# One transformer block with routed experts: tokens laid out by attention group, and Q, K and V from high and low parts

### What is the reference?

```python
h = concatenate([einsum('bnf,fd->bnd', patches, W), txt], axis=1)        # 64 x 228 x 192
# attention on layernorm(h): 12 heads of 16, P = 4 groups, A = 8 shared tokens
qkv = (x @ Wqkv).reshape(B, N, 3, H, hd)
aux = broadcast_to(t[:, None, :A].transpose(0, 1, 3, 2, 4), (B, P, H, A, hd))
img = t[:, A:].reshape(B, inner, P, H, hd).transpose(0, 2, 3, 1, 4)      # t is q, k, v; inner = 55
attn = softmax(einsum('bphqd,bphkd->bphqk', qf, kf))
out = einsum('bphqk,bphkd->bphqd', attn, vf)
aux_out = out[:, :, :A].mean(axis=1)
h = h + (concatenate([aux_out, img_out], axis=1) @ Wproj + bproj)
# mixture of experts on layernorm(h): 8 experts, 2 for each token, and a shared one
scores = sigmoid(x @ router_w.T); idx = top_k(scores + balance_bias, 2)
out = h + relu(x @ w_fc)**2 @ w_proj + sum_k weight_k * (relu(x @ w1[e_k])**2 @ w2[e_k])
```

### What was edited?

- The embedding works on chunks of two positions of all 64 images and stores their rows into a buffer of 256 rows an image, ordered by two halves, in each of which every row of 128 partitions pairs two groups; the eight shared tokens are stored four times. Text rows and padding are copied into it by DMA at the start.
- An image is now a tile of 128 partitions by two rows, already in group order, so that the copies that sorted columns go. Rows that are copies or padding are sent to dump rows in the routing scatter.
- Channels are split 128 + 64 and heads 8 + 4, instead of 96 + 96 and two halves by groups.
- The transposed tokens are split into a high and a low part in fp32r; K, Q and V are five one-pass matmuls for each output tile (the two parts of the last 64 channels share one operand).
- The first layer norm is applied on ScalarE instead of GpSimd, which computes the shift.
- The orders of all engines in a step change, and the routing runs one image later. The weights of the experts travel in two more columns of x2 instead of a buffer of their own.

```diff
+            n_txt = txt.shape[1] // 2
+            for gg in range(2):
+                sp.dma_start(seq[:, 128 * gg + 126 - n_txt:128 * gg + 126, :], txt.rearrange("b (u g) c -> g b u c", g=2)[gg, :, :, :])\
+                  .then_inc(rest_out, 16)
+            sp.wait_ge(zpad_set, 1)
+            sp.dma_start(seq.rearrange("b (g r) c -> (b g) r c", g=2)[:, 126:128, :], zpad[:, :, :]).then_inc(rest_out, 16)
...
+                if isinstance(c, int) and c < FIRST:
+                    for j in range(2):
+                        for gg in range(2):
+                            for t in range(2):
+                                act.dma_start(by_group[gg, 2 * (2 * c + j) + t, :, :], emb[i][B * j:B * j + B, :])\
+                                   .then_inc(emb_out[i], 16)
+                else:
+                    for gg in range(2):
+                        act.dma_start(by_group[gg, c + 2 * AUX - FIRST, :, :], emb[i % RING][B * gg:B * gg + B, :])\
+                           .then_inc(emb_out[i % RING], 16)
...
-            for c in range(-2, 7):
+            for c in range(-3, 7):
...
-            for c in range(3, 11):
+            for c in range(3, 12):
...
+            def store(to, of, done):
+                for gg in range(2):
+                    sp.dma_start(inner(to, gg), of[SL * gg + AUX:SL * gg + KEYS, :, :]).then_inc(done, 16)
+                sp.dma_start(to[0:AUX, :], of[0:AUX, 0, :]).then_inc(done, 16)
...
+                    pool.tensor_tensor(mr[:, :], mv[:, :, 0], rstd[:, :], ALU.mult).then_inc(ln_mr, 1)
+                    pool.wait_ge(ln_mr, s + 3)
+                    pool.tensor_tensor(shift[:, :], mr[:, :], minus[:, :], ALU.mult).then_inc(ln_shift, 1)
...
+            def parts(n, m):
+
+                a, b = slice(128 * n, 128 * n + m), slice(256 + 128 * n, 256 + 128 * n + m)
+                return ((xh[:, a], wa_high), (xh[:, a], wa_low), (xl[:, a], wa_high), (xh[:, b], wb_high), (xh[:, b], wb_low))
+
+            def project(to, first):
+
+                for i, (xp, wp) in enumerate(parts(0, 256)):
+                    last = pe.matmul(to, wp[:, first:first + 128], xp, start=(i == 0), stop=(i == 4))
+                return last
...
+                    pe.wait_ge(x_split, s + 2)
+                    project(px[:, 0:256], 0)
+                    project(px[:, 256:512], 128).then_inc(k_mm, 1)
...
+                    wait(pe, av_ev, half_done(s - 1, 0))
+                    project(q_v, 256).then_inc(q_mm, 1)
+                    wait(pe, h1_ready, s)
+                    for t in range(2):
+                        for i, (xp, wp) in enumerate(parts(t, 128)):
+                            last = pe.matmul(v_v[:, t, :], xp, wp[:, 2 * CH:3 * CH], start=(i == 0), stop=(i == 4))
+                    last.then_inc(v_mm, 1)
...
+                    x_i = x2[(c - 2) % 4]
+                    pe.wait_ge(x2_ready, s - 1)
+                    pe.wait_ge(sub_done, half_done(s, 0) if cur else 2 * B)
+                    for t in range(2):
+                        pe.transpose(x2t_v[0][:, t * 128:(t + 1) * 128], x_i[:, t, 0:C0], ident[:, :])
+                    for t in range(2):
+                        last = pe.matmul(x2t_v[1][C1 * t:C1 * t + C1, :], x_i[:, t, C0:CH], ident[:, :], start=True, stop=True)
+                    last.then_inc(x2_tr, 1)
...
+                            pe.matmul(to, x2T[:, t * 128 + half:t * 128 + half + 64], rt0[:, :], start=True, stop=False)
+                            last = pe.matmul(to, x2T[:, 256 + half:320 + half], rt1[:, t, :], start=False, stop=True)
...
+                    for cc, R in enumerate((R0, R1)):
+                        for t in range(2):
+                            for r in range(R):
+                                strip = slice(32 * r, 32 * r + 32)
+                                for gg in range(2):
+                                    g = 2 * t + gg
+                                    last = pe.matmul(sc[SL * gg:SL * gg + SL, r, 256 * cc + 128 * t:256 * cc + 128 * t + 128],
+                                                     qT[strip, cc, g * SL:(g + 1) * SL],
+                                                     kbd[strip, cc, g, :, :].rearrange("p h k -> p (h k)"), start=True, stop=True)
+                    last.then_inc(s_mm, 1)
...
+                    for t in range(2):
+                        last = act.activation(xn[:, t, :], h[(c + 2) % 4][:, t, :], ACT.Identity, bias=shift[:, t:t + 1],
+                                              scale=rstd[:, t:t + 1])
+                    last.then_inc(xn_ready, 1)
...
+                    act.activation(xh[:, :], px[:, :], ACT.Copy).then_inc(x_high, 1)
...
+                if cur:
+                    find_max(1)
+                    subtract_max(1)
+                if prev:
+                    dve.wait_ge(ot_ev, s)
+                    dve.tensor_reduce(auxs[:, :, :], oT[:, :, :].rearrange("p c (g a) -> p c a g", a=SL)[:, :, 0:AUX, :], AXX, ALU.add)\
+                       .then_inc(aux_sum, 1)
+                    dve.wait_ge(aux_sum, s)
+                    dve.tensor_scalar(oT[:, :, 0:AUX], auxs[:, :, :], 1.0 / GROUPS, None, ALU.mult).then_inc(aux_ready, 1)
+                if cur:
+                    find_max(0)
                 if prev:
                     dve.wait_ge(proj_mm, s)
-                    wait(dve, h1_st[(c - 1) % 2], 16 * (2 * k + (c - 1) // 2))
+                    wait(dve, x2_ready, s - 1)
+                    wait(dve, h1_st[(c - 1) % 2], 48 * (2 * k + (c - 1) // 2))
                     dve.tensor_tensor(h1[(c - 1) % 2][:, :, :], pr_v, h[(c - 1) % 4][:, :, :], ALU.add).then_inc(h1_ready, 1)
                 if cur:
-                    normalise(0)
+                    subtract_max(0)
                 if prev:
-                    wait(dve, x2_ready, s - 1)
                     dve.wait_ge(h1_ready, s)
-                    for t in range(2):
-                        last = dve.bn_stats(stats2[:, t, :], h1[(c - 1) % 2][:, t, :])
-                    last.then_inc(ln2_stats, 1)
-                    dve.wait_ge(ln2_stats, s)
-                    dve.memset(carrier[:, :], 0.0)
-                    for t in range(2):
-                        last = dve.bn_aggr(mv2[:, t, :], stats2[:, t, :])
-                    last.then_inc(ln2_mv, 1)
-                if is_image(k, c - 3):
-                    find_rows(k, c - 3)
-                if is_image(k, c - 2):
-                    choose(k, c - 2)
+                    spread(stats2, mv2, h1[(c - 1) % 2], ln2_stats, ln2_mv, s - 1)
                 if cur:
                     normalise(1)
-                if nxt:
-                    subtract_max(0)
-                    subtract_max(1)
+                if is_image(k, c - 4):
+                    find_rows(k, c - 4)
+                if is_image(k, c - 3):
+                    choose(k, c - 3)
                 if cur:
-
-                    dve.wait_ge(ot_ev, s + 1)
-                    dve.tensor_reduce(auxs[:, :, :], auxp[:, :, :, :].rearrange("p c g a -> p c a g"), AXX, ALU.add).then_inc(aux_sum, 1)
-                    dve.wait_ge(aux_sum, s + 1)
-                    for t in range(2):
-                        last = dve.tensor_scalar(oT[0:KC, :, t * HT:t * HT + AUX // 2], auxs[:, :, t::2], 1.0 / GROUPS, None, ALU.mult)
-                    last.then_inc(aux_ready, 1)
+                    normalise(0)
+                if two:
+                    dve.wait_ge(x_high, s + 3)
+                    wait(dve, v_mm, s + 2)
+                    dve.tensor_tensor(xl[:, :], px[:, 0:256], xh[:, 0:256], ALU.subtract)
+                    dve.tensor_tensor(xh[64:128, 256:512], px[0:64, 256:512], xh[0:64, 256:512], ALU.subtract)\
+                       .then_inc(x_split, 1)
+                if three:
+                    wait(dve, ln_shift, s + 3)
+                    dve.wait_ge(h_in[(c + 3) % 4], 16 * (k + (c + 3) // 4 + 1))
+                    spread(stats, mv, h[(c + 3) % 4], ln_stats, ln_mv, s + 3)
...
-                sp.dma_start(wt[i][:, :, :], weights[:, bass.ds(u * UT, UT)].rearrange("m (p j) -> p m j", j=J))\
-                  .then_inc(y_in[i], 16)
```

More of the change, by code:

```diff
@@ L20 @@
 ROW = CH + 2
+FULL = ROW + 2
 def wait(eng, sem, value):
@@ L46, in embed_patches @@
     rounds = chunks // RING
-    assert chunks == rounds * RING and m == 128
+    B = m // 2
+    FIRST = AUX // 2
+    COPIES = 2 * GROUPS
+    assert chunks == rounds * RING and m == 128 and seq.shape[0] == B and FIRST < RING
+    by_group = seq.rearrange("b (g r) c -> g r b c", g=2)
     with ExitStack() as ctx:
@@ L208, in attention_and_routing @@
[L208 to L218, removed]
@@ new lines, in attention_and_routing @@
+        o = [sb("o0", [128, 2, C0]), sb("o1", [128, 2, C1])]
+        oT = sb("oT", [128, 2, 256])
+        auxs = sb("auxs", [128, 2, AUX])
+        h1 = [sb(f"h1_{i}", [128, 2, CH]) for i in range(2)]
+        x2 = [sb(f"x2_{i}", [128, 2, FULL]) for i in range(4)]
```

(203 more changed lines are left out.)

455 lines of the change are left out of this document (234 added, 221 removed).

### What did one profiled run look like?

The page is one execution under the profiler, slowest core; times in us unless marked ns, Lnnn a source line. Parts: engine busy times, 40 slices in busy tenths (PEclk is TensorE's granted clock), DMA queues, the critical chain, the costliest instruction groups (busy, mean ns, idle before and its releaser), DMA issues. The chain is left out here.

```text
span 1979.9 us, 52978 instructions
## 1 busy us (share of the span) xinstructions
PE 1793.9 (91%) x16788; PEld 1602.6 (81%) x16788; DVE 1400.7 (71%) x4399; ACT 995.7 (50%) x2386; POOL 941.5 (48%) x1142
## 2 busy tenths in 40 slices
PE   5999999589999999999999999973999999969998
PEld 5999999477777777777777777763999999968887
DVE  3666666357777777777777777764788888846777
ACT  3454444055555655556565555631455555525554
POOL 0000000237777777777777767753566666551110
PEclk9999999799999999999999999975999999989999
DMA  6777776202222222222222222215777777767986
GB/s 168 256 298 257 223 265 211 70 23 63 66 61 61 59 59 65 61 60 58 61 64 61 63 57 61 64 48 122 214 219 221 218 219 220 218 196 236 293 294 232
DMA packets 178509, 285.41 MB, mean 144 GB/s; under 512 B 60245, under 2 KB 129154, under 8 KB 178452
## 3 DMA queue, kind: packets, MB, share of 16 engines
q1 hardware_dynamic: 117108, 203.39, 34.4%
q0 software_dynamic: 35232, 58.07, 10.1%
q10 hardware_dynamic: 26112, 23.23, 3.7%
HBM read 191.23 MB, written 93.18 MB: 144 GB/s over the span
## 5 line engine op out<-in xcount | busy, mean ns | idle before, releaser
L92 PE MATMUL emb_ps<-w_tok_parts,pat_high 121*128 121x384 f32 x1176 | 339.8, 362 | 22.8 <-DVE pat_low L111 22.8
L428 POOL DMA_INDIRECT slots_dram<-x,posi x256 | 294.4, 1150 | 72.8 <-issue 72.8
L882 POOL DMA_INDIRECT y_rows_dram<-y_x,dest_i x244 | 234.7, 962 | 162.9 <-DVE y_x L955 121.4
L94 PE MATMUL emb_ps<-w_tok_parts,pat_low 121*128 121x192 f32 x1176 | 295.9, 252 | 0.0
L92 PEld LDWEIGHTS emb_ps<-w_tok_parts,pat_high 121*128 121x128 f32 x1176 | 223.0, 190 | 25.0 <-issue 18.2
L130 ACT ACTIVATE pat_high<-pat 121x1536 fp32r<-121x1536 f32 x98 | 145.9, 1489 | 188.6 <-DMA pat<-patches 100.0
L94 PEld LDWEIGHTS emb_ps<-w_tok_parts,pat_low 121*128 121x128 f32 x1176 | 226.5, 193 | 0.0
L111 DVE TENSOR_TENSOR pat_low<-pat,pat_high 121x1536 fp32r<-121x1536 f32 x98 | 171.6, 1751 | 39.4 <-ACT pat_high L130 39.3
L944 PE MATMUL yp_x<-w_x,hT_x 96*128 96x192 f32 x976 | 178.5, 326 | 0.1
L32 POOL MEMSET ident_a<- 128x128 f32 x1 | 0.2, 205 | 365.6 <-POOLq L48 365.6
L986 ACT ACTIVATE xT_high_x<-tp_x 96x512 fp32r<-96x512 f32 x122 | 72.5, 594 | 169.5 <-PE tp_x L925 167.1
(11 more groups left out here) (158 smaller groups left out, 4384.9 us busy)
## 6 DMA issues: line engine op xcount, KB each, us to landing
pat<-patches SPq DMA_DIRECT2D x98, 726.0 KB
w_x<-w_experts SPq DMA_DIRECT2D x122, 288.0 KB
x_x<-slots_dram SPq DMA_DIRECT2D x122, 194.0 KB
y_c<-y_rows_dram SPq DMA_DIRECT2D x38, 576.0 KB, 6.3
h_dram<-h SPq DMA_DIRECT2D x64, 171.0 KB
x_dram<-x SPq DMA_DIRECT2D x64, 171.0 KB
x_c<-x_dram POOLq DMA_DIRECT2D x38, 288.0 KB, 6.2
hs_c<-h_dram SPq DMA_DIRECT2D x38, 288.0 KB, 4.3
```

What stands on the lines that cost most here:

```text
L92: pe.matmul(ps[i][:, :, :].rearrange("p a c -> p (a c)"), high[i][:, t, :], w_parts[:, t, :, :].rearrange("p a c -> p (a c)"), start=(t == ...
L94: last = pe.matmul(ps[i][:, 0, :], low[i][:, t, :], w_parts[:, t, 0, :], start=False, stop=(t == kt - 1))
L428: pool.indirect_dma_start(slots, bass.IndirectOffsetOnAxis(ap=posi[i % 2][:, n, t:t + 1], axis=0), x2[i][:, t, :], None).then_inc(sent[i], 16)
L882: pool.indirect_dma_start(y_rows, bass.IndirectOffsetOnAxis(ap=dest_i[c % R][:, n:n + 1], axis=0), y[c % R][:, n, :], None).then_inc(y_st[ ...
```

### How long did it take before?

| | |
|---|---|
| time, median of 3 (lowest to highest) | 1977.41 us (1974.27 to 1977.54) |
| profiled execution | 1981.54 us, span 1979.9 us |
| busy over the span | TensorE 91%, its weight loads 81%, VectorE 71%, ScalarE 50%, GpSimd 48% |
| TensorE busy, 0 to 440 us (embedding) | 389.24 us |
| 500 to 1300 us (attention) | 739.67 us |
| 1380 to 1700 us (routed experts) | 319.15 us |
| 1700 to 1980 us (shared expert, sum) | 251.79 us |

### What did the forecast say?

TensorE was taken to set attention's pace, with VectorE within half a microsecond after the change. Attention's 83 us less, some 8 us later start, about 7 us for a pipeline step and little from the last stage gave 1911 us, between 1860 and 1970.

### What happened to the run time?

The edit cost 6.0% of the run time.

The changed kernel takes 2090.43 us (median of 4, 2088.63 to 2114.08) where the kernel before takes 1977.47 in the same rounds: a ratio of 1.0597, 95% interval 1.0536 to 1.0658. Its profiled span is 2087.0 us, 107.1 more than before.

| us from the start | before | after | added |
|---|---|---|---|
| first matmul of the embedding | 18.0 | 22.1 | (4.1, part of the next) |
| first residual sum of attention | 416.4 | 428.2 | 11.8 |
| from the first to the last residual sum | 915.6 | 951.9 | 36.3 |
| routed experts, first to last matmul of layer two | 381.2 | 381.5 | 0.3 |
| last stage, first to last matmul of layer two | 183.5 | 237.6 | 54.1 |

A forecast was written before the change was run, and what follows sets the result against it.

The forecast's parts named there:

- a gain of 83 us in attention: Attention stage: 64 images at 1.3 us less each make 83 us less.
- the work of the engines: Attention, per image: TensorE's floor falls 1.5 us to near 12.3; VectorE goes from 11.1 to 11.8 us.
- 13.3 us an image: Attention loop: an image takes 13.3 instead of 14.6 us, as waits between both in-order engines take part of the gain.
- VectorE's time put at its work alone: Attention: two subtractions from PSUM add about 0.7 us, so VectorE goes from 11.1 to 11.8 us an image.
- the last stage "gains little": Last stage: without its small weight loads it gains little; no size given.
- the start: Start of a stage TensorE bounds: text copied ahead of the first patches makes it some 8 us later.
- the longer pipeline: One more pipeline step costs about 7 us.
- The strongest way to be slower: Attention: eight heads' normalising behind routing makes VectorE and TensorE wait mutually; 15.2 us an image, 2030 us; any slowdown 0.17.

### Why was the prediction wrong?

The forecast was 1911 us, between 1860 and 1970, by a gain of 83 us in attention; the change made the kernel slower, 2090 us against 1977.

**The main cause.** Two faults that have nothing to do with the arithmetic make up the whole slowdown. In the last stage, GpSimd's load of x waits for VectorE's sum, since the experts' weights now lie in that tile: this one wait put into the kernel before made its last stage 238.9 us instead of 183.5 and the kernel 2.7% slower (2.0 to 3.4), and without it the changed kernel's last stage takes 183.4 us and the kernel 2043.7 (median of 4, 2013 to 2060). In attention, VectorE's loop came to lie where each branch back has to fetch instructions: 12 stalls of 2.8 to 3.4 us. Moved by 32 tiny memsets ahead of it, the unaltered loop needs 55.0 us instead of 62.2 for four images, and the kernel takes 2024.3 us (2012 to 2078). With both undone it takes 1973.5 us, the same as before (ratio 0.9949 to 1.0008).

**Right: the work of the engines.** I put a one-pass matmul with 128 stationary columns at 0.14 us; it starts every 0.12, and V's every 0.11. I put TensorE near 12.3 us an image, some waits included, and VectorE at 11.8; with the loop moved they are busy 11.4 and 11.5 (548.75 and 553.71 us for the 48 images from 609.8 to 1270.2 us).

**Half right where the loop doesn't stall: 13.3 us an image, with VectorE close behind TensorE.** The first four images, in straight code, take 53.3 us, but in the loop moved by memsets four take 55.0, which is 13.8 an image against 14.5 before. So the forecast gain of 83 us was too large even without the stalls: attention is 48 us shorter with the loop moved (868.0 against 915.6), and 32 with the last stage's wait gone as well (883.4, at a lower granted clock). What sets this pace stays open. It isn't the scores' wait for the router's exponentials: with that wait removed four images still took 54.9. VectorE, busy 11.5 of 13.8 us, is a candidate, and TensorE counts too, since rounds at 0.85 of its clock took 57.4.

**Wrong: VectorE's time put at its work alone.** I added up VectorE's instructions and put the fetching of them at nothing. The rows of the kernel before could not show the fetches, because its loop happens to lie well: its page has 26 packets of instructions, none of them between 546 and 1268 us while the loop runs, and the changed kernel's 85, about five in each round with a stall. A forecast that moves an engine's instructions about has this as a risk that no row prices, and I didn't allow for it in the range. The price depends on who sets the pace. The old loop with 90 memsets ahead of it stalls just as often, for 3.0 us each time, and loses 1.1 to 1.9 us a stall (937.9 us of attention against 924.2 and 915.6 in two runs without stalls); the new one loses 7.2, more than twice the stall. Part of this goes with TensorE's clock: 0.87 of full speed was granted from 900 to 1100 us of the changed kernel and 0.99 from 600 to 1100 us with the loop moved, and at 1.2 GHz the matmuls of K start every 0.21 us instead of 0.12. Rounds of four images at about the same granted clock tell the two apart. At 0.94 they take 60.1 us with the stall and 55.5 without; at 0.84 62.7 with it, and at 0.85 57.4 without. So the stall is worth about 5 us there and the clock the rest. That the stalls lower the clock isn't shown: over attention 0.89 and 0.90 were granted in the two kernels where the new loop stalls, and 0.97, 0.95 and 0.91 in the three where it doesn't.

The Trainium skill, page "Runtime: NRT & Kernel Launch", section "Instruction fetch mechanics", says that a taken branch whose target isn't in the window of two pages that the engine holds has to fetch that page by DMA before it goes on. The trace agrees: 12 branches back, 12 stalls of about 3 us, 59 packets more. The section gives the blocks as 16 KiB; on this queue the extra packets have about 8 KB each.

**Wrong: the last stage "gains little".** I counted the small loads that go and passed over the wait that came, one line of the full diff that isn't printed above (`+ wait(pool, second, u - 3)` ahead of GpSimd's load of x). It was the larger term, 54 us. The chain to price was load, transposes, layer one, layer two, sum, next load of the same buffer: with four buffers, a load that starts only after the sum arrives too late, and TensorE waits up to 2.9 us for it.

**Undersized: the start.** I allowed 8 us for text copied ahead of the patches. The first matmul is 4.1 us later, and attention starts 11.8 us later in the changed kernel, 28 later in the kernel with both faults undone. More than the text, the traces point to ScalarE's stores of the embedded rows: for the four copies of the shared tokens it issues eight stores for each of the first chunks, where the kernel before issues one of 0.34 us. Its timeline in the changed kernel:

```profile
49.70 5.13 ACTq L149 DMA_DIRECT2D seq_dram<-emb  x8
54.93 1.48 ACT L159 ACTIVATE pat_high<-pat 121x1536 fp32r<-121x1536 f32 x1 [3.77 <-issue]
54.96 10.02 ACTq L149 DMA_DIRECT2D seq_dram<-emb  x8
65.08 1.48 ACT L159 ACTIVATE pat_high<-pat 121x1536 fp32r<-121x1536 f32 x1 [8.67 <-issue]
```

Issuing takes ScalarE 5 to 10 us in a chunk, and the split of the next patches waits behind it. This is read from the traces and wasn't tried by itself. The start varies from 415 to 447 us between runs of kernels with this embedding, against 409 to 416 with the old one, so the stores don't always cost much. In the two latest, at 444 and 447 us, TensorE waits about 22 us for patches split late and is granted 0.96 of its clock over the embedding, and single stores take up to 2.8 and 3.5 us to issue; in the earliest the clock is 1.00 and no issue takes more than 1.4 us. Why the issues differ stays open. In the kernel with both faults undone, attention is 32 us shorter and begins 28 us later, and that leaves no gain. So without the two faults the forecast is still 62 us too low: 51 us of attention's gain that didn't come and 20 more at the start, less what the longer pipeline, put at 7 us, didn't take (in the changed kernel the hand-over to the routed experts is 3.0 us longer).

**The strongest way to be slower** that I named, 15.2 us an image through VectorE and TensorE waiting for each other, has nearly the right size (62.2 us for four is 15.6) by luck, for a reason that doesn't hold: the same order, moved, runs at 13.8.

### What carries over to other kernels?

Look in a diff for each buffer that gets a new reader: the wait that keeps its next load away is a new term, and here it cost more than everything that the loads saved. When an engine's code moves, compare the packets of the instruction queues and look for idle time with no releaser at the branch back of a loop; a few idle instructions ahead of the loop tell whether its place is the cause. A stall can cost less than its length, as in the old loop (1.1 to 1.9 us of 3.0), or more, as in the new one (about 5 of 3.1 at the same granted clock); the price is read from the length of the rounds, not of the stall.

### What did the runs show of the hardware that was not expected?

The place of a loop among an engine's instructions decided whether it ran without a stall: 32 places moved the stalls out of the new loop (85 packets to 25), 90 places moved them into the old one (26 to 87). Where it lay badly, VectorE stood still for 2.8 to 3.4 us at each branch back, and about five packets came in every round; where it lay well, none came from its second round to its last (580 to 1249 us with the loop moved). Issuing stores holds ScalarE: eight took 5.13 us in one chunk and 10.02 in the next, against 0.34 for the one store of a chunk in the kernel before.
